# One gather of each of two heads moved from GpSimd to SyncE, as single-row transfers

## The diff under test

For heads 1 and 3 the last of the 16 gathers of each batch leaves GpSimd's loop. SyncE takes it over: it writes the column of 128 row numbers to HBM, reads it back as one row into one partition, loads the numbers into registers 32 at a time, and issues one transfer of 1 KB for each partition, 256 in a batch, into a tile of its own for each of the two heads. Head 3's rows are placed between SyncE's routed load and its `adjT` load, head 1's behind its store. VectorE signals when the numbers are chosen and waits until they have been written out before it overwrites them; TensorE reads the new tile for the sixteenth product of those heads.

```diff
+ROW_HEADS, ROW_GROUP = (1, 3), 32
...
+        row_list = nc.dram_tensor("row_list", (P, 1), I32).ap()
...
+        row_index = sb("row_index", [1, P], I32, c)
+        single = {h: sb(f"single{h}", [P, 2 * D], F32, c) for h in ROW_HEADS}
...
+        def gathered(j, batch, half):
+            each, first = (2 * TOP - 1, TOP - 1) if j in ROW_HEADS else (2 * TOP, TOP)
+            return 16 * (each * batch + first + TOP * half)
...
+            def single_rows(batch, h):
+                column = h * TOP + TOP - 1
+                sp.wait_ge(single_chosen[h], batch + 1)
+                sp.dma_start(row_list, index_next[:, column:column + 1]).then_inc(index_out[h], 16)
+                sp.wait_ge(index_out[h], 16 * (batch + 1))
+                sp.dma_start(row_index[:, :], row_list.rearrange("p o -> o p")).then_inc(index_back[h], 16)
+                sp.wait_ge(index_back[h], 16 * (batch + 1))
+                wait(sp, S["diag_used"], 2 * (HEADS * (batch - 1) + h) + 2)
+                sp.nop(nofuse=True)
+                for j in range(P // ROW_GROUP):
+                    places = [sp.alloc_register(f"place{next(serial)}") for _ in range(ROW_GROUP)]
+                    sp.load(places, row_index[0:1, j * ROW_GROUP:(j + 1) * ROW_GROUP])
+                    for r in range(ROW_GROUP):
+                        p = j * ROW_GROUP + r
+                        place = sp.snap(places[r], donate=True, min_val=0, max_val=HEADS * KEYS * KEYS - 1)
+                        sp.dma_start(single[h][p:p + 1, :], io["memory"][bass.ds(place, 1), :])\
+                            .then_inc(single_in[h][j], 16)
+                    for place in places:
+                        sp.free_register(place)
...
             def body(b, front, choice, back):
...
+                if back:
+                    single_rows(b - 2, ROW_HEADS[1])
+                if front:
                     wait(sp, S["conv_made"], 2 * b)
                     sp.dma_start(adjT[:, :], io["adjT"][bass.ds(b, 1), :, :].rearrange("o n d -> (o n) d"))\
                         .then_inc(S["adj_in"], 16)
                 if back and attends(b - 2, 0):
                     store(b - 3)
+                if choice:
+                    single_rows(b - 1, ROW_HEADS[0])
...
-                        for k in range(TOP):
+                        for k in range(TOP - (h in ROW_HEADS)):
...
+                    if h in ROW_HEADS and k == TOP - 1:
+                        for arrived in single_in[h]:
+                            wait(pe, arrived, 16 * ROW_GROUP * (batch + 1))
+                        row = single[h]
...
-                        pe.wait_ge(rows_in[h % 4], 16 * TOP * (2 * batch + h // 4 + 1))
+                        pe.wait_ge(rows_in[h % 4], gathered(h % 4, batch, h // 4))
...
+                    for row_head in ROW_HEADS:
+                        if row_head // 2 == j:
+                            wait(dve, index_out[row_head], 16 * batch)
                     own.do(dve.tensor_tensor(two(index_next[:, cols]), found[:, 1, :, :], two(head_base[:, cols]),
                                              ALU.add))
                     wait(dve, S["soft_out"], 4 * batch + j + 1)
                     link(dve.tensor_reduce(soft_sum[:, :], soft[:, :, :], AX.X, ALU.add))
+                    for row_head in ROW_HEADS:
+                        if row_head // 2 == j:
+                            dve.sem_inc(single_chosen[row_head], 1)
```

More of the change, by code:

```diff
@@ L1 @@
+import itertools
 import concourse.bass as bass
@@ L1274, in later_layers @@
         rows_in = [sem(f"rows_in{j}", c) for j in range(4)]
+        single_in = {h: [sem(f"single_in{h}_{j}", c) for j in range(P // ROW_GROUP)] for h in ROW_HEADS}
+        single_chosen, index_out, index_back = (
+            {h: sem(f"{n}{h}", c) for h in ROW_HEADS} for n in ("single_chosen", "index_out", "index_back"))
+        row_list = m["row_list"]
+        assert max(ROW_HEADS) < HEADS // 2
+        def gathered(j, batch, half):
+            each, first = (2 * TOP - 1, TOP - 1) if j in ROW_HEADS else (2 * TOP, TOP)
+            return 16 * (each * batch + first + TOP * half)
         block = c.enter_context(nc.Block())
@@ L1323, in _ @@
                 .then_inc(S["carried_in"], 16)
+            serial = itertools.count()
+            def single_rows(batch, h):
[17 more added lines that the diff above has]
+                        sp.free_register(place)
             experts = io["route_wr"].rearrange("(l e k p) c -> e p l k c", l=2, e=17, k=2)
@@ L1517, in front, with gathered_products @@
                     yield from layer(b)
-            def gathered_products(n, h, k0):
+            def gathered_products(batch, n, h, k0):
                 for k in range(k0, k0 + 4):
@@ L1558, in back @@
                     if q == 0:
-                        pe.wait_ge(rows_in[h % 4], 16 * TOP * (2 * batch + h // 4 + 1))
+                        pe.wait_ge(rows_in[h % 4], gathered(h % 4, batch, h // 4))
                         wait(pe, S["kv_ready"], n)
-                    gathered_products(n, h, 4 * q)
+                    gathered_products(batch, n, h, 4 * q)
                     if q == 3:
@@ L2043, in copy_index @@
                 for j in range(4):
-                    wait(dve, rows_in[j], 16 * TOP * (2 * batch - 1 + half))
+                    wait(dve, rows_in[j], gathered(j, batch - 1, half))
                 cols = slice(half * 4 * TOP, (half + 1) * 4 * TOP)
```

## What the kernel has to compute

```python
b, n, d = x.shape
q = (x @ Wq).reshape(b, n, HEADS, DIM) * DIM ** (-0.5)
kv_scores, indices = _pk(x, Wq_pk, pk_keys)      # 16 best of 128 x 128 key pairs, softmax of their scores
offsets = jnp.arange(HEADS, dtype=indices.dtype) * NUM_KV
ind = indices + offsets[None, None, :, None]
k = jnp.einsum('bnhk,bnhkd->bnhd', kv_scores, keys_table[ind])
v = jnp.einsum('bnhk,bnhkd->bnhd', kv_scores, values_table[ind])
sim = jnp.einsum('bihd,bjhd->bhij', q, k)
causal = jnp.tril(jnp.ones((n, n), dtype=bool))
sim = jnp.where(causal, sim, neg)
attn = jax.nn.softmax(sim, axis=-1)
out = jnp.einsum('bhij,bjhd->bhid', attn, v)
return out.transpose(0, 2, 1, 3).reshape(b, n, HEADS * DIM) @ Wo
```

## Where the time went without the edit

| | |
|---|---|
| time, median of 3 runs (lowest to highest) | 13975.56 us (13974.77 to 13976.17) |
| profiled execution, its time / its span | 13929.33 us / 13927.5 us |
| busy: POOL / PE / DVE / ACT | 72% / 66% / 62% / 40% of the span |
| gathers of the memory rows on POOL (L1367) | 8192, busy 7815.6 us |
| the chain that ended last | POOL 25%, PE 19%, issue 14%, DVE 11% |
| queue of the gathers | 29.1% of 16 DMA engines' time |
| queue of SyncE's transfers | 2.9% |

### Profiler output for the unedited kernel

How to read it: one execution, slowest core, us unless ns; L and a number is a source line. 1 busy time by engine, 2 the same in 40 slices (tenths; PEclk the granted TensorE clock), 3 DMA queues, 4 the chain that set the end, 5 groups by cost and what they waited for, 6 DMA issues and landing times.

```text
span 13927.5 us, 237533 instructions
## 1 busy us (share of the span) xinstructions
PE 9255.5 (66%) x66479; PEld 8202.0 (59%) x66479; DVE 8608.6 (62%) x34439; ACT 5542.5 (40%) x15103; POOL 10063.9 (72%) x10520
## 2 busy tenths in 40 slices
PE   2566520001777777777887787787777787777785
PEld 1455520001577777777776777777767777777775
DVE  9666643334666666666666666666666666666663
ACT  0233300001444544444444444444444444444442
POOL 0677777775577777777777777777777777777777
PEclk9777755555788888888888888888888888888887
DMA  5000012221233333333333333333333333333333
GB/s 213 10 7 6 6 36 23 23 23 20 74 109 111 109 110 110 109 109 111 109 110 109 110 109 109 111 109 110 109 109 109 110 109 109 109 109 109 111 108 100
DMA packets 584717, 1256.44 MB, mean 90 GB/s; under 512 B 207145, under 2 KB 309050, under 8 KB 574652
## 3 DMA queue, kind: packets, MB, share of 16 engines
q0 software_dynamic: 466976, 1089.02, 29.1%
q1 hardware_dynamic: 107132, 140.66, 2.9%
q10 hardware_dynamic: 9504, 12.98, 0.3%
HBM read 1153.16 MB, written 88.80 MB: 89 GB/s over the span
## 4 chain that ended last, share of the span: by engine, by line
POOL 25%; PE 19%; issue 14%; DVE 11%; ACT 3%; DMA 3%; DVEq 0%; POOLq 0%; ACTq 0%; PEldq 0%
POOL ring L1367 25%; PE kT_ps L1526 5%; PE v_ps L1527 5%; DMA ring<-in_memory,index 3%; DVE diag L2111 1%; PE wide L1391 1%; PE wide L1400 1%; PE wide L1383 1%; ACT diag L1730 1%; PE wide L1507 1%; PE wide L1417 1%; DVE vals_i L2037 1%; DVE rest L2036 1%; PE wide L1418 1%; PE wide L1419 1%
## 5 line engine op out<-in xcount | busy, mean ns | idle before, releaser
L1367 POOL DMA_INDIRECT ring<-in_memory,index x8192 | 7815.6, 954 | 2669.9 <-issue 2415.3
L1526 PE MATMUL kT_ps<-diag,ring 128*128 128x128 f32 x16384 | 3699.2, 313 | 692.1 <-DMA ring<-in_memory,index 682.0
L1527 PE MATMUL v_ps<-ring,diag 128*128 128x128 f32 x16384 | 3631.5, 308 | 0.0
L1526 PEld LDWEIGHTS kT_ps<-diag,ring 128*128 128x128 f32 x16384 | 2954.4, 225 | 795.9 <-issue 662.8
L1527 PEld LDWEIGHTS v_ps<-ring,diag 128*128 128x128 f32 x16384 | 2948.7, 225 | 0.0
L842 POOL DMA_INDIRECT sorted_src<-moved,place x1120 | 1113.6, 994 | 704.0 <-DVE place L754 377.8
L931 POOL DMA_INDIRECT rows<-node_table,index x1056 | 998.1, 945 | 341.4 <-issue 331.7
L1730 ACT ACTIVATE diag<-ident,mem_w 128x128 f32<-128x128 f32 x4096 | 1244.6, 386 | 0.0
L2111 DVE TENSOR_SCALAR diag<-ident,mem_w 128x128 f32<-128x128 f32 x4096 | 876.1, 303 | 199.0 <-PE v_ps L1527 157.6
L1011 PE MATMUL ends_ps<-ident,ends 128*32 128x128 f32 x3 | 0.8, 411 | 1401.3 <-DVEq L1167 1401.3
L1011 PEld LDWEIGHTS ends_ps<-ident,ends 128*32 128x32 f32 x3 | 0.3, 120 | 1401.7 <-DVEq L1167 1401.6
(11 more groups left out here) (470 smaller groups left out, 20428.7 us busy)
## 6 DMA issues: line engine op xcount, KB each, us to landing
ring<-in_memory,index POOLq DMA_INDIRECT x8192
running<-zero_row SPq DMA_DIRECT2D x48, 1024.0 KB, 26.3
routed<-in_route_wr SPq DMA_DIRECT2D x128, 257.0 KB
sorted_src<-moved,place POOLq DMA_INDIRECT x1120, 2.1
rows<-node_table,index POOLq DMA_INDIRECT x1056, 2.9
segment_first<-zero_row SPq DMA_DIRECT2D x16, 1024.0 KB, 17.9
running<-state ACTq DMA_DIRECT2D x66, 192.0 KB, 2.2
adjT<-in_adjT SPq DMA_DIRECT2D x128, 64.0 KB, 1.9
```

The source lines that it names most:

```text
L1367: pool.indirect_dma_start(out=ring[:, (h % 2) * TOP + k, :], out_offset=None, in_=io["memory"], in_offset=bass.IndirectOffsetOnAxis(ap=ind ...
L1526: pe.matmul(kT_ps[:, 0:D], row[:, 0:D], d, start=(k == 0), stop=(k == TOP - 1))
L1527: last = pe.matmul(v_ps[:, 0:D], d, row[:, D:2 * D], start=(k == 0), stop=(k == TOP - 1))
```

## On the chip

The kernel now needs 0.73% less time.

Beside each other on one chip the changed kernel took 13871.74 us (median of 4 runs, 13851.69 to 13887.67) and the kernel before 13975.17 us (13972.78 to 13976.17): ratio 0.9927, 95% interval [0.9914, 0.9940], 103 us or 0.7% faster. A second comparison gave the change 13880.37 us (7 runs) and the kernel before 13928.54 us (10 runs), ratio 0.9968 [0.9957, 0.9979], 48 us faster.

The account below looks back on a forecast made before the run. GpSimd's gathers were taken to set the pace, 161 us a batch; two fewer save 2.5 us a batch, 161 us over 64 batches. 13975.6 less 150 to 160 gives about 13820 us; predicted 13825 us, range 13800 to 14100.

Parts of the forecast that it names:

- Faster, because GpSimd issues fewer gathers: Batch loop: GpSimd, at 1.257 us a gather, sets the pace; 2 of 128 gathers fewer save 2.5 us a batch.
- TensorE has 8.8 us of room, so nearly all of 2.5 us a batch reaches the end: Batch loop: TensorE waits 8.8 us a batch for gathered rows, more than the 2.5 us saved, so 150 to 160 us arrive.
- SyncE keeps up, at about 145 us a batch: SyncE's stream: 256 rows at 0.49 us, register loads, index trips and old transfers make about 145 us, under 158.
- the 35 us: Batch loop: attention wants adjT about 35 us into the batch; its load was forecast 18 us in.
- About 0.3 us of issue after each gather: GpSimd in the batches: a gather takes 0.946 us, then about 0.3 us of issue, summed as 483.3 us idle.
- The feared other side: SyncE: at 0.6 us a row it is full, adjT some 10 us late each batch, time near 14400 us; slower 0.27.

## Looking back

### Why the prediction was right about the direction and the range, and too high about the gain

- **Faster, because GpSimd issues fewer gathers: right.** GpSimd's gathers came every 1.258 us (1,272 in 1,600 us) without a real pause and set the pace, 161.1 us a batch of 128. Taking two away made the kernel 103 us faster beside the kernel before (13871.7 against 13975.2 us). With the two gathers left out and nothing put on SyncE it was 100 us faster (13828.9 against 13928.9 us): that removal is the source of the gain.
- **TensorE has 8.8 us of room, so nearly all of 2.5 us a batch reaches the end: this step failed.** The forecast took TensorE's wait for gathered rows as room. Much of that wait lay over work of VectorE and ScalarE that TensorE needs next in any case. With two gathers left out and nothing put on SyncE, TensorE's waits for gathers fell by 489 us from 4000 to 13400 us, but the batch became only 1.9 us shorter, from 161.1 to 159.2 us, and waits for VectorE's `za` went from 134.8 to 203.6 us, for ScalarE's `e_mem` from 89.1 to 200.0 us, for ScalarE's `hT` from 61.3 to 198.2 us. The main cause of the missing third is the pace of the loop of TensorE, VectorE and ScalarE itself: with 8 gathers of every 128 left out, GpSimd could have made a batch in 150 us, and it took 158.4 us, GpSimd then waiting 527.7 us for TensorE. The whole kernel gained 159 us there instead of some 640. The 158.4 us are a mean of short turns of 157 us and long ones of 160 to 162 us. 126 gathers take 126 x 1.258 = 158.5 us: they are felt in the short turns, but in a long turn, which is as long as 128 gathers, taking two away brings next to nothing. Of 58 turns with 126 gathers and nothing on SyncE, 24 took 160 us or more, and the mean was 159.2 us.
- **SyncE keeps up, at about 145 us a batch: right in the outcome, but the sum is 11 us short.** A row cost 0.42 us, less than the 0.49 us forecast (59.87 us for 128, of which three loads of 32 registers took 6.4 us). One load of 32 registers took 2.1 us instead of 1. Writing a column of row numbers to HBM and reading it back, with the first register load, took 14.8 and 13.1 us instead of 4.5 + 1. And the way back to the start of SyncE's loop, 6.8 us in one turn (9185.8 to 9192.5 us), was in the sum at nothing; no run shows what takes these 6.8 us. Together SyncE was busy or on its own trips for all but 3.8 us of a batch of 159.8 us. The load of the adjacency tile `adjT` moved to within 0.6 us ahead of the store and still came in time in steady turns, about 10 us ahead of its first use (issued at 9110.5 us, used by VectorE at 9120.2 us). The forecast had it issued 18 us into a batch and wanted at 35 us, which leaves 17 us; no row of the trace that it names shows the 35 us.
- **About 0.3 us of issue after each gather: right, but the row for it was misread.** The 483.3 us of "issue" in 1310 gaps belong to all instructions on the gathered slots, TensorE's too. GpSimd alone had 375.0 us in 1231 gaps, 0.30 us each. No term of the forecast changes by it.
- **The start of the pipeline was not in the sum.** In the first batch with memory attention the `adjT` load stood behind 128 rows, TensorE waited 14.9 us for it, once. With the load put ahead of the rows the kernel took 13853.9 us, against 13880.4 us of the change on that chip; about half of these 26 us is that wait, and the other half isn't traced.
- **The price of the transfers: nothing in the sum, some 30 us measured.** With the rows fetched by old numbers, and no column written or read back, the kernel took 13858.6 us, against 13828.9 us with nothing on SyncE; some 13 us of it is the same wait at the start. With the columns written and read back but no rows fetched it took 13821.2 us, so these trips cost nothing. The remaining 17 us or so were not traced to one mechanism. It isn't TensorE's waits for the rows: with rows fetched but never waited for or read the batch still took 159.9 us. It isn't a full SyncE either: with the rows alone SyncE waited 28 us a batch for other engines. Contention of the transfers with other traffic is one cause that is left; no run tried it.

The forecast 13825 us with a range of 13800 to 14100 us held the measured 13871.7 us; two thirds of the forecast gain arrived. The feared other side, a row at 0.6 us and SyncE full, did not come, but at 3.8 us of slack it was nearer than the forecast had it: 145 us of 158, 13 us of slack.

The Trainium skill, Perfetto Trace Analysis, section DMA Optimizations, says that spreading DMAs over the engines that can issue them may help when making the descriptors is what an engine is busy with. The trace agrees for two gathers a batch, 103 us; the run with eight left out shows the limit here, 158.4 us a batch.

### What to carry to other kernels

An engine's wait for a buffer is not room: what ends last may be hidden just below it. Before an engine is unloaded at a price, leave the work out for nothing, once by the amount planned and once by several times as much; the second run shows the next floor (here 158.4 us under 161.1 us). Look at single turns as well as at their mean: here the floor moved between 157 and 162 us from turn to turn. And when a queue's program order is changed, look at its first turns as well as at the steady ones: a load behind 128 small transfers cost 13 us once, and putting it ahead of them cost nothing.

### What the runs showed of the hardware beyond the forecast

**Two levels of GpSimd's gathers.** In the edges' part, which the change does not touch, one gather has a median of 944 ns in six of the ten traces and 946 or 947 ns in the other four (the lines are of the kernel before, of the change, and of the run with eight gathers left out, in which the first memory gather starts as late as in the change):

```profile
L931 POOL DMA_INDIRECT rows<-node_table,index x1056: 938/944/1046, 1982.4 to 3320.8; - x176
```

```profile
L935 POOL DMA_INDIRECT rows<-node_table,index x1056: 941/947/1022, 1995.1 to 3336.7; - x176
```

```profile
L935 POOL DMA_INDIRECT rows<-node_table,index x1056: 939/947/1026, 1994.3 to 3335.8; - x176
```

The memory gathers go with it (946 against 949 ns from 8000 to 9600 us), and it is not tied to the chip: on one chip the change and the run with eight gathers left out had 947 ns, the run in which the rows were fetched but not read 944 ns. At the long level the first memory gather came 11 to 16 us later (3609 to 3611 against 3595 to 3598 us), most of which is there ahead of the first of the gathers above (1995.1 against 1982.4 us), so it isn't their 3 ns. 3 ns on each of 8,192 memory gathers are 25 us more, by estimate together some 40 us. That would explain the kernel before at 13975 us in the first comparison, whose chip has no number on record, and 13929 us on two numbered chips, but no trace of an execution at 13975 us exists, so it is inferred. The change was traced twice, both times at the long level; the 103 us would then be the comparison at one level, and the 48 us that of a long one with a short one. A kernel whose loop, and not its gathers, sets much of the pace would also lose less than 40 us at the long level. At the short level the kernels with all 256 transfers took 13858.5 us (rows fetched but not read) and 13858.6 us (no column of numbers written or read back), 70 us under 13929 us, so the change itself may be worth some 70 us there and 100 us at the long level; no run compares the two kernels at one level for certain.

**A column of 4-byte numbers written to HBM is slow.** SyncE waited 7.8 us for the write of 128 numbers, one from each partition, to land (877.1 us / 113), while a 64 KB `adjT` load landed in 1.8 us and a write of 192 KB to HBM, issued by ScalarE, in 2.5 us. The Trainium skill, DMA: Bandwidth & Descriptors, section Specifications, says that below 512 bytes a transfer goes through a read-modify-write. No run here shows that mechanism; the time agrees with small writes being dear. The kernel time did not suffer (13821.2 us with two such writes a batch, 13828.9 us with none).

**Small transfers are cheap to issue.** A 1 KB row from a computed address took its queue 225 ns, 0.42 us with the register work for its address and 0.47 us with the loading of its number as well, where the kernel before took 0.35 to 0.38 us for the issue alone of a load to all 128 partitions:

```profile
L1356 SPq DMA_DIRECT2D single<-in_memory x16384: 224/225/304, 3552.0 to 13736.0; - x200
```

```profile
L1352 SPq TENSOR_LOAD <-row_index x512: 2025/2123/2216, 3549.8 to 13720.6; - x171
```

Loading 32 registers takes 2.1 us, 66 ns each, against 268 ns for one alone.
